# Edge networks and key channels of the second layer computed inside the gather stages of the first

### What is the reference?

```python
# layer 0, run twice (head = src, tail = dst)
def _hop(emb, head, tail, rel_e, W, N):
    a_input = jnp.concatenate([emb[head], emb[tail]], axis=-1)
    e = jnp.sum(a_input @ W * rel_e, axis=-1)
    e = jax.nn.leaky_relu(e, NEG_SLOPE)
    ...                                   # softmax over the edges of a head
    agg = jax.ops.segment_sum(emb[tail] * alpha[:, None], head, num_segments=N)
    return agg + emb

# layer 1: d = 64, s = 8; edge_inv = 64 and edge_sh = 8 values of each edge, of the input alone
def _mlp(x, W1, W2, W3):
    h = jax.nn.gelu(x @ W1)
    h = jax.nn.gelu(h @ W2)
    return h @ W3
def f(W1, W2, W3):
    tp = (x_src[:, :, None] * edge_sh[:, None, :]).reshape(n_edges, d * s)
    out1 = jnp.concatenate([x_src, tp], axis=-1)
    out2 = _mlp(edge_inv, W1, W2, W3)
    return out1 * out2
edge_key = f(Wk1, Wk2, Wk3)
q = node_feat[edge_dst]
k0 = edge_key[:, :d]
k1 = edge_key[:, d:].reshape(n_edges, d, s)
scal = jnp.concatenate([q * k0, jnp.einsum('ed,eds,es->ed', q, k1, edge_sh)], axis=-1)
edge_logit = scal @ W_logit
...                                       # softmax over the edges of a node, then sums of edge values
```

### Which lines change?

- **layer 0's gather stage** now also makes layer 1's per-edge values. Each of its 55 iterations (two gather groups) takes one group of layer 1: it loads 64 x 512 edge inputs, runs both networks' first and second layers, spreads the squared values over 128 partitions with a 0/1 matrix (`pick`), multiplies, and sums the key channels with matmuls against a regrouped `Wk3`. The first pass does 55 groups, the second the other 55. The 128 x 512 result goes to `c.keys` in DRAM and the value network's hidden rows to `c.hidden`.
- The same stage has five buffers for gathered rows in place of two; the gather takes its indices directly from `c.recS` (no copies by ScalarE); the one-hot is made already turned, from positions broadcast by DMA, in bf16, with the table split in three bf16 parts, in place of an fp32 one-hot transposed by TensorE and copied by ScalarE. ScalarE copies an iteration's rows in the iteration after it.
- **layer 1's logits stage** loads `c.keys` and keeps only the gather, the destination rows, one 128 x 512 product, the projection and the store of the gathered rows. The one-hot moves from GpSimd to VectorE. `segment_exp` takes its logits from SBUF, not DRAM.
- **`prepare`** gets a stage `harmonic_rows`, which writes the squared values, transposed and split in three bf16 parts, to DRAM. Positions in DRAM are bf16. The zero fill of `adj` goes in 55 DMAs, not 40.

```diff
         c.x = sb("x", [P, BLOCKS, D])
         c.src_dram = nc.dram_tensor("src_dram", (P, STEPS + U), I32, kind="Internal").ap()
...
+        c.locS_dram = nc.dram_tensor("locS_dram", ((STEPS + U) * P,), BF16, kind="Internal").ap()
+        c.sh2 = nc.dram_tensor("sh2", (4 * QUADS * PARTS * W,), BF16, kind="Internal").ap()
+        c.keys = nc.dram_tensor("keys", (P, STEPS * P), F32, kind="Internal").ap()
+        c.hidden = nc.dram_tensor("hidden", (D, (STEPS + U) * P), F32, kind="Internal").ap()
+        c.loc_dram = nc.dram_tensor("loc_dram", ((STEPS + U) * P,), BF16, kind="Internal").ap()
         c.val_dram = nc.dram_tensor("val_dram", (P, STEPS * 9), F32, kind="Internal").ap()
         c.recS_dram = nc.dram_tensor("recS_dram", (P * STEPS, 4), I32, kind="Internal").ap()
...
+        c.adj = nc.dram_tensor("adj", (P * ITERS * CLEAR, 1), F32, kind="Internal").ap()
         c.entry, c.entryI = c.recS[:, 0:STEPS, 3].bitcast(F32), c.recS[:, 0:STEPS, 0]
         c.table = nc.dram_tensor("table", (NP, 2 * D), F32, kind="Internal").ap()
...
                 def root(ins):
                     ins.then_inc(s_q, 1)
                     dve.wait_ge(s_r, 1)
...
+                dve.wait_ge(s_k, 16 * 10)
+                for b in range(2):
+                    v.link(V.tensor_copy(K3[b * D:(b + 1) * D, 0:4, :],
+                                         wide[b * D:(b + 1) * D, :].rearrange("p (d c t) -> p t c d", c=4, t=2)[:, b, :, :]))
                 v.link(V.tensor_copy(typ[:], c.recS[:, 0:STEPS, 2]))
                 layernorm_relu(v, V, root, c.x, emb, t)
                 v.link(V.tensor_copy(res[:], emb[:]))
...
         for hop in range(2):
-            layer0_tables(nc, c, f"l0t{hop}", emb, T1, RW)
-            layer0_logits(nc, c, f"l0a{hop}", G, L, T1, typ, clear=hop == 0)
+            layer0_tables(nc, c, f"l0t{hop}", emb, t.w, T1, RW)
+            layer0_logits(nc, c, f"l0a{hop}", G, L, T1, typ, K.s, K.w, K3, pick, u, hop)
             segment_exp(nc, c, f"l0e{hop}", L, c.penS, 1)
             with nc.psum_tensor(f"l0ps{hop}", [P, 28, P], F32) as ps:
...
+            v.link(V.tensor_copy(parts[:, :, 0, :], T1[:]))
+            v.link(V.tensor_tensor(T1[:], T1[:], parts[:, :, 0, :], ALU.subtract))
+            v.link(V.tensor_copy(parts[:, :, 1, :], T1[:]))
+            v.link(V.tensor_tensor(parts[:, :, 2, :], T1[:], parts[:, :, 1, :], ALU.subtract))
         @block.sync
         def _(sp):
...
+def layer0_logits(nc, c, name, G, L, T1, typ, W1, W2, K3, pick, u, hop):
...
+            for g in range(GROUPS):
+                y = g % DEEP
+                if g >= DEEP:
+                    pool.wait_ge(s_used, g - DEEP + 1)
+                    pool.wait_ge(s_keep, g - DEEP + 1)
+                for k in range(U):
+                    nc.gpsimd.indirect_dma_start(
+                        out=R[y][:, k, :], out_offset=None, in_=c.table,
+                        in_offset=bass.IndirectOffsetOnAxis(ap=c.recS[:, g * U + k, 1:2], axis=0)).then_inc(s_g[y], 16)
+        @block.sync
+        def _(sp):
+            def source_rows(g, h):
+                sp.wait_ge(s_ht, g + 1)
+                apart(sp, c.s_apart)
+                sp.dma_start(loc[h][:], c.locS_dram[ds(g * W, W)].partition_broadcast(P)).then_inc(s_loc[h], 16)
+            source_rows(0, 0)
+            with sp.Fori(0, ITERS) as i:
+                source_rows(i * RING + 1, 1)
+                source_rows(i * RING + 2, 0)
+                if hop == 0:
+                    sp.dma_start(clear[:, ds(i * CLEAR, CLEAR)].rearrange("p (a f) -> p a f", a=3),
+                                 bc(c.zeros[:, None, 0:CLEAR // 3], [P, 3, CLEAR // 3])).then_inc(s_clear, 16)
+            sp.wait_ge(s_loc[0], 16 * (ITERS + 1))
+            if hop == 0:
+                sp.wait_ge(s_clear, 16 * ITERS)
...
+            def edges(n):
+                e0 = some(nc, ACTIVATION, c.edge0, (base + n) * U, U, E)
+                for k in range(U):
+                    act.dma_start(ea[:, k * P:(k + 1) * P], a["l1_edges"][:, ds(e0[k], P)]).then_inc(s_ea, 16)
+            def harmonics(n):
+                act.dma_start(sh[:], c.sh2[ds((base + n) * (PARTS * W), PARTS * W)].rearrange("(r f) -> r f", r=PARTS)
+                              ).then_inc(s_sh, 16)
+            def keep(i, j, m):
                 for h in range(RING):
...
+                    y, rows = landed(j, m, h)
+                    act.wait_ge(s_g[y], rows)
+                    A.copy(G[:, ds((i * RING + h) * U, U), :], R[y][:, :, 0:D]).then_inc(s_keep, 1)
+            def first_gelu(n):
+                act.wait_ge(s_m1, n + 1)
+                edges(n + 1)
+                A.activation(g1[:], ps_m[:], ACT.Gelu_apprx_tanh).then_inc(s_a1, 1)
+            def second_gelu(n, again):
+                act.wait_ge(s_m2, n + 1)
+                A.activation(gk[:], ps_g[:], ACT.Gelu_apprx_tanh).then_inc(s_a2, 1)
+                if again:
+                    act.wait_ge(s_hs, n * 16)
+                A.activation(gv, ps_v[D:P, :], ACT.Gelu_apprx_tanh).then_inc(s_av, 1)
+            def keep_hidden(n):
+                act.wait_ge(s_av, n + 1)
+                act.dma_start(c.hidden[:, ds((base + n) * W, W)], gv).then_inc(s_hs, 16)
+            def iteration(i, j, m):
+                first = isinstance(i, int) and i == 0
+                if not first:
+                    keep(i - 1, *((j, m - 1) if m else (j - 1, DEEP - 1)))
+                act.wait_ge(s_kd, i + 1)
+                harmonics(i + 1)
+                if not first:
+                    act.wait_ge(s_ks, i * 16)
+                A.copy(kk[:], ps_k[:]).then_inc(s_kc, 1)
+                second_gelu(i + 1, True)
+                act.wait_ge(s_kc, i + 1)
+                act.dma_start(c.keys[:, ds((base + i) * W, W)], kk[:]).then_inc(s_ks, 16)
+                first_gelu(i + 2)
+                keep_hidden(i + 1)
...
         @block.vector
         def _(dve):
             V = nc.vector
...
+            def turned_onehot(h, loads):
+                dve.wait_ge(s_loc[h], loads * 16)
+                V.tensor_scalar(HT[h][:], loc[h][:], c.iota_p[:, 0:1], None, ALU.is_equal).then_inc(s_ht, 1)
+            def outer(i):
+                dve.wait_ge(s_a2, i + 1)
+                for n in range(4):
+                    dve.wait_ge(s_b, i * 4 + n + 1)
+                    V.tensor_tensor(u[:, n, :], ps_b[n % 2][:], gk[:], ALU.mult).then_inc(s_u, 1)
+            def scores(i, j, m, h):
+                g = i * RING + h
+                y, rows = landed(j, m, h)
+                dve.wait_ge(s_s, g + 1)
+                turned_onehot((h + 1) % RING, i + 1 + (h + 1) // RING)
+                v = Chain(dve, s_v, g * 4)
+                v.link(V.tensor_tensor(one[:], bc(c.iota[:, None, 0:D], [P, U, D]),
+                                       bc(typ[:, ds(g * U, U)].unsqueeze(2), [P, U, D]), ALU.is_equal))
+                dve.wait_ge(s_g[y], rows)
+                V.tensor_tensor(S[:], ps_s[h], R[y][:, :, D:], ALU.add).then_inc(s_used, 1)
+                dve.wait_ge(s_used, g + 1)
+                v.link(V.tensor_tensor(S[:], S[:], one[:], ALU.mult))
+                v.link(V.tensor_reduce(e[:], S[:], AX.X, ALU.add))
+                v.link(V.scalar_tensor_tensor(L[:, ds(g * U, U), 0], e[:], 0.2, e[:], ALU.mult, ALU.max))
+            dve.sem_inc(s_ht, RING)
+            turned_onehot(0, 1)
+            def iteration(i, j, m):
+                scores(i, j, m, 0)
+                outer(i)
+                scores(i, j, m, 1)
+            loop(dve, iteration)
         @block.tensor
         def _(pe):
             T = nc.tensor
...
+            def first_layer(n):
+                pe.wait_ge(s_ea, (n + 1) * (16 * U))
+                T.matmul(ps_m[:], W1[:], ea, start=True, stop=True).then_inc(s_m1, 1)
+            def second_layer(n):
+                pe.wait_ge(s_a1, n + 1)
+                for out, b in ((ps_g, 0), (ps_v, D)):
+                    last = T.matmul(out[:], W2[b:b + D, :], g1[b:b + D, :], start=True, stop=True)
+                last.then_inc(s_m2, 1)
+            def spread(i, n, read):
+                if n == 0:
+                    pe.wait_ge(s_sh, (i + 1) * 16)
+                if read or n >= 2:
+                    pe.wait_ge(s_u, i * 4 + n - 1)
+                T.matmul(ps_b[n % 2][:], pick[:, n, :], sh[:], start=True, stop=True).then_inc(s_b, 1)
+            def tiles(x, b):
+                return x.rearrange("p (a b e) -> p b a e", b=2, e=P)[:, b, :, :]
+            def key_rows(i, read):
+                half = W // 2
+                if read:
+                    pe.wait_ge(s_kc, i)
+                pe.wait_ge(s_a2, i + 1)
+                apart(pe, c.s_apart)
+                for b in range(2):
+                    T.matmul(ps_k[b * D:(b + 1) * D, 0:half], K3[b * D:(b + 1) * D, 4, :], tiles(gk[b * D:(b + 1) * D, :], b),
+                             start=True, stop=True)
+                for n in range(4):
+                    if n < 2:
```

(216 more changed lines are left out.)

427 lines of the change are left out of this document (119 added, 308 removed).

### What does the profiler show before the change?

One profiled execution on the slowest core, in us unless ns is written; L12 is line 12 of the kernel. 1 busy time (PEld: TensorE's weight loads), 2 busy tenths in 40 slices (PEclk: granted clock), 3 DMA queues, 4 the chain that ended last, 5 costly groups with the idle time before them and its releaser, 6 DMA issues. The chain is left out here.

```text
span 5408.4 us, 93160 instructions
## 1 busy us (share of the span) xinstructions
PE 3550.8 (66%) x17895; PEld 2378.4 (44%) x17896; DVE 3488.2 (64%) x8341; ACT 1368.3 (25%) x4652; POOL 3158.5 (58%) x3529
## 2 busy tenths in 40 slices
PE   0334434555584555585999999768888886845556
PEld 0233324444474444372444444335555554335555
DVE  8877764444474444475666666589989872156665
ACT  0000001222111222111222222157777761011111
POOL 0277744777505777503777777458888870047774
PEclk9999999999995555596999999789999997978887
DMA  0232223443201111202333433311111115623332
GB/s 21 33 58 55 56 56 112 148 143 93 33 0 44 49 49 49 34 0 71 92 92 93 92 91 93 61 23 33 33 33 32 35 28 212 263 62 78 76 78 44
DMA packets 417606, 371.96 MB, mean 69 GB/s; under 512 B 221295, under 2 KB 333487, under 8 KB 412302
## 3 DMA queue, kind: packets, MB, share of 16 engines
q1 hardware_dynamic: 269454, 282.27, 17.9%
q0 software_dynamic: 83840, 87.88, 9.1%
q10 hardware_dynamic: 64256, 1.13, 0.6%
HBM read 290.07 MB, written 80.89 MB: 69 GB/s over the span
## 5 line engine op out<-in xcount | busy, mean ns | idle before, releaser
L1564 ACT ACTIVATE l1vxs<-l1vxa,l1val 128x64 f32<-128x64 f32 x2640 | 649.0, 395 | 222.8 <-POOL l1vxa L1527 222.8
L1020 POOL DMA_INDIRECT l3aY<-rows,l3src x440 | 428.2, 973 | 472.8 <-POOLq L111 339.0
L559 POOL DMA_INDIRECT l0a1R<-table,l0a1idx x440 | 442.8, 1006 | 341.9 <-ACT l0a1idx L571 233.3
L1905 POOL DMA_INDIRECT recS_dram<-rbuf,idx x416 | 411.1, 988 | 355.0 <-DVE idx L2066 240.0
L559 POOL DMA_INDIRECT l0a0R<-table,l0a0idx x440 | 434.3, 987 | 206.2 <-issue 125.5
L1539 POOL DMA_INDIRECT adj<-l1vent,l1ventI x440 | 438.8, 997 | 121.6 <-issue 115.2
L1270 POOL DMA_INDIRECT l1aR<-rows,l1aidx x444 | 431.2, 971 | 122.1 <-issue 122.1
L1650 PE MATMUL l1vps_s<-l1vY,l1vH 128*128 128x291 f32 x1760 | 493.3, 422 | 0.6 <-DVE l1acc L1598 0.6
L1444 PE MATMUL l1aps_d<-l1K,l1ag 64*128 64x512 f32 x880 | 490.1, 638 | 0.6 <-DVE l1am L1402 0.6
L1402 DVE TENSOR_TENSOR l1am<-l1aps_d,l1sh 128x512 f32<-128x512 f32 x440 | 301.0, 688 | 215.9 <-PE l1aps_d L1444 212.1
L1120 PE MATMUL l3aps_s<-l3aY,l3aH 128*128 128x193 f32 x880 | 245.0, 440 | 243.9 <-DVE l3aY L1058 243.9
(11 more groups left out here) (542 smaller groups left out, 7274.8 us busy)
## 6 DMA issues: line engine op xcount, KB each, us to landing
l2A<-adj SPq DMA_DIRECT2D x39, 1600.0 KB, 14.9
adj<-zeros SPq DMA_DIRECT2D x40, 1000.0 KB, 5.2
l1aloc<-loc_dram SPq DMA_DIRECT2D x111, 256.0 KB, 3.4
l3aloc<-loc_dram SPq DMA_DIRECT2D x111, 256.0 KB
row<-in_src_by_tile SPq DMA_DIRECT2D x106, 256.0 KB
l1aea<-in_l_edges SPq DMA_DIRECT2D x444, 32.0 KB
l_G<-l1aR SPq DMA_DIRECT2D x110, 128.0 KB
l_hidden<-l1ag SPq DMA_DIRECT2D x110, 128.0 KB, 2.3
```

The lines of the kernel that those rows point to most:

```text
L559: nc.gpsimd.indirect_dma_start(out=R[h][:, k, :], out_offset=None, in_=c.table, in_offset=bass.IndirectOffsetOnAxis(ap=idx[h][:, k:k + 1], ...
L1020: nc.gpsimd.indirect_dma_start(out=Y[y][:, k, D:2 * D], out_offset=None, in_=c.rows_flat, in_offset=bass.IndirectOffsetOnAxis(ap=src[:, g ...
L1564: last = A_.activation(view[:, s, :], xa[h][:, k, :], ACT.Copy, scale=val[:, ds(at + k, 1), 1 + s:2 + s].rearrange("p a f -> p (a f)"))
L1905: last = nc.gpsimd.indirect_dma_start(out=c.recS_dram, out_offset=bass.IndirectOffsetOnAxis(ap=idx[h][:, k:k + 1], axis=0), in_=rbuf[h][:, ...
```

### What were the times without the change?

| | |
|---|---|
| time, median of 3 runs | 5448.83 us (5404.5 to 5461.95) |
| the profiled execution's own time | 5410.27 us |
| its span | 5408.4 us |
| granted TensorE clock, mean over the span | 0.886 |
| TensorE busy (share of span) | 3550.8 us (66%) |
| VectorE busy | 3488.2 us (64%) |
| GpSimd busy | 3158.5 us (58%) |
| ScalarE busy | 1368.3 us (25%) |
| main hardware DMA queue | 269,454 packets, 17.9% of 16 engines' span |
| gathers of each gather stage (440 indirect DMAs) | mean 987 ns in the first pass of layer 0, 1006 ns in the second, 971 ns in layer 1 |

### What happened to the run time?

Change in run time: -6.8%.

| | before | after |
|---|---|---|
| time, median | 5443.22 us (4 runs, 5404.5 to 5461.95) | 5061.04 us (4 runs, 5036.66 to 5090.87) |
| ratio | | 0.9316, 95% interval 0.9261 to 0.9372 |
| the profiled execution's own time | 5410.27 us | 5079.86 us |
| its span | 5408.4 us | 5078.1 us |
| granted TensorE clock, mean over the span | 0.886 | 0.826 |

The time fell by 382 us between the medians, 7.0% (6.8% by the ratio in the table).

What follows compares the result with a forecast made beforehand. Gathers were to bound layer 1's logits stage, a serial loop the merged gather stages: 5449 - 398 + 60 + 65 + 30 = 5206 us. It predicted 5205 us, between 5070 and 5370.

Steps and rivals of the forecast that it cites:

- The logits stage loses its matmuls and then runs at the gathers' pace, about 570 us: -398 us.: Layer 1's logits stage: nearly all matmuls leave, gathers bound it at 550 us, about 570 with two buffers; 398 us removed.
- under 3 us given to TensorE and VectorE together: Layer 1's logits stage after the change: work left per group on TensorE and VectorE, against 5.0 us for four gathers.
- TensorE, busy for 967.42 of 968 us, bounds the old stage.: Layer 1's logits stage before the change: it lasts 968 us and TensorE is busy for 967.42 of them.
- The serial loop of a merged iteration takes 11.2 us: +60 us for both hops.: Layer 0's gather stages: key rows, gelu, scores, outer products in series take 11.2 us, 616 us a stage, +60 for both.
- The estimate of TensorE's part ran from 7 to 11 us: Layer 0's merged gather stages: moved work and slot rows on TensorE, 7 to 11 us per iteration of two groups.
- A denser TensorE should raise the clock of the second hop.: Layer 0's second gather pass, at a granted clock of 0.50 before: more TensorE work should rather raise that clock.
- the feared 15.5 us an iteration: Strongest opposite case: both merged stages become TensorE chains of 15.5 us an iteration, 853 us each, total 5680 us.
- Harmonic rows +65, splits, weights and transposes +30.: New serial harmonic rows stage, about 10,750 small packets, +65 us; splits, weight loads and transposes, +30 us.

### Why was the prediction right in direction and too cautious in size?

The main cause of the measured 382 us: layer 1's logits stage fell from 968 to 574 us, because TensorE's network and key channel work and GpSimd's one-hot and product left it together, and the places that they went to had room. In the kernel before, leaving out the outer channels alone was worth 15 us of its logits stage and relieving GpSimd alone 2 us, both together 198 of the 401 that the change took; the rest came with the network matmuls and what else moved, and was not taken apart. In the two gather stages of layer 0 (hop 1 and hop 2) the moved work runs beside gathers that take as long: with it left out of the changed kernel, the two hops shrank by only 57 us together.

- *The logits stage loses its matmuls and then runs at the gathers' pace, about 570 us: -398 us.* It took 574, -394. TensorE's rest came to 3.4 us a group (375.74 us at a granted clock of 0.50), more than the under 3 us given to TensorE and VectorE together, but still less than the gathers' 5. Gathers do pace it: with one of four kept it took 381 us. In the timeline of the changed kernel they follow each other at 1.25 us, with short gaps between groups:

```profile
2905.27 0.94 POOL L1425 DMA_INDIRECT l1aR<-rows,l1src  x1 [0.30 <-issue]
2906.52 0.94 POOL L1425 DMA_INDIRECT l1aR<-rows,l1src  x1 [0.30 <-issue]
...
2907.77 0.94 POOL L1425 DMA_INDIRECT l1aR<-rows,l1src  x1 [0.31 <-issue]
```

  The Trainium skill ("DMA: Bandwidth & Descriptors", section "SWDGE vs HWDGE vs iDMA") says that descriptors of DMAs issued from GpSimd are made in software by one of its cores. The trace agrees in what it can show: each gather holds GpSimd for 0.94 us, and a one-hot of 1.58 us put back into the same queue for each group lengthened the stage by 159 us.

- *TensorE, busy for 967.42 of 968 us, bounds the old stage.* True, but only half: in the kernel before with its outer channels left out the stage took 954 us, with the one-hot and the product moved off GpSimd 967, and with both edits 771. GpSimd's in-order loop, with the loads of positions that it waits for, was a second limit of the same length. The number came out since the change also takes the one-hot and the product from GpSimd, a part of the diff that the prediction does not mention; so far the right size was luck. Had the diff left them there, the sum would have been far off: the one-hot alone, put back on GpSimd in the changed kernel, cost those 159 us.

- *The serial loop of a merged iteration takes 11.2 us: +60 us for both hops.* This term was mis-sized, and it is the step that failed. With one gather of four kept, the chain takes 10.30 us an iteration; with the moved work left out, the gathers take 10.21; the two together 10.49. The stages grew by 12 and 1 us, 13 in place of 60. That holds a second thing that had no term: the rebuilt gather stage, without the moved work, is 15 and 26 us shorter than the old one, and the moved work adds 26 and 27 to it. The estimate of TensorE's part ran from 7 to 11 us, and it was busy for 538 / 55 = 9.8 at a granted clock of 0.81 and 0.83. Handoffs cost little, and I put that down to the order of the work: work of neighbouring iterations lies between them, as the timeline of the changed kernel shows (one iteration from the two halves of the second layer to the same of the next):

```profile
1200.57 1.11 PE L753 MATMUL l0a0ps_g<-l0a0g,l0K 64*128 64x512 f32 x1
...
1200.57 1.11 PE L753 MATMUL l0a0ps_v<-l0a0g,l0K 64*128 64x512 f32 x1
...
1201.94 1.02 PE L748 MATMUL l0a0ps_m<-l0a0ea_gv,l0K 64*128 64x512 f32 x2
...
1202.16 0.60 ACT L667 ACTIVATE l0a0gk<-l0a0ps_g 128x512 f32<-128x512 f32 x1
...
1202.89 0.52 PE L129 MATMUL l0a0ps_s<-l0T,l0a0HT 128*128 x12
...
1208.13 2.74 PE L781 MATMUL l0a0ps_k<-l0u,l0K 128*64 128x256 f32 x12
...
1210.81 1.11 PE L753 MATMUL l0a0ps_g<-l0a0g,l0K 64*128 64x512 f32 x1
```

  While ScalarE makes `gk` (1202.16), TensorE does the next first layer and the slot rows. The two halves of the second layer, on 64 rows each, start at the same 1200.57 and end together. The Trainium skill ("TensorEngine Tiling (Array Packing)", section "Key Properties") says that tiles of the array can run in parallel; the trace agrees, 1.11 us for both.

- *Five buffers* for gathered rows in the hops were taken for granted. They carry the result: with two, and rows still copied out an iteration late, the kernel took 6301.65 us, and a hop some 1198.

- *A denser TensorE should raise the clock of the second hop.* The granted clock rose from 0.50, the lower of its two levels, to 0.81, while that of the first hop fell from 1.00, the upper, to 0.83, and the feared 15.5 us an iteration did not come. The Trainium skill ("TensorE: Matmul & The Clock Gate", section "Part 1: The HAM clock gate") has the clock gated by how busy TensorE has been; the second hop agrees, and the first, denser and yet lower, shows that busy share alone does not foretell a stage's clock.

- *Harmonic rows +65, splits, weights and transposes +30.* The start grew by 57.1 us in all, 47 of them the new stage, and 19 us were saved behind the logits stage. So the 95 us were nearer 38. This and the hops' term make 104 of the 145 us by which the sum of 5206 was too high. Another 20 us were saved between the stages and had no term: 224 to 220 us behind the first hop, 243 to 227 behind the second.

- Layer 1's output stage, which the diff leaves alone, is 41.6 us longer in the trace of the changed kernel, and had no term. The length goes with the granted clock there (0.95 in one trace, 0.63 and 0.50 in the other). Variants of the kernel before were traced with the longer form too, and the changed kernel without the moved work with the shorter. That it changes from one execution of a kernel to the next is inferred from times in two groups about 45 us apart.

### What carries over to other kernels?

An engine that is busy for 99.9% of a stage is not proof that it alone bounds it: add up, for each in-order queue, busy time, issue gaps and the waits that its own loop causes, and look for a second limit of the same length before pricing a relief. Work that depends on inputs alone can be moved under a stage that is paced by GpSimd's gathers: here a chain as long as the gathers (10.30 us for two groups against 10.21) cost 57 us in two stages of 590, and its leaving, together with the one-hot's and the product's move off GpSimd, took 394 from the stage that held it; enough buffers between the two are part of the move, not a detail. Compare like executions stage by stage: a shift of 45 us in code that nobody touched can hide an eighth of a gain.

### What was not expected of the hardware?

- In the kernel before with the outer channels of layer 1's logits stage left out (486 of TensorE's 967 us), the granted clock fell from 0.97 to 0.71 and the remaining 64x512 fp32 matmuls took 879 ns a record, not 606: TensorE's busy time fell only from 967 to 858 us. A lighter TensorE looked nearly as full.
- With TensorE 90% busy the merged stages of the changed kernel ran at 0.81 and 0.83, while a stage at 32% (hop 1 without the moved work, 181 us of 568) was granted 1.00, and the same work in hop 2 0.50.
- The 12 stores of the harmonic rows, 224 KB each in packets of 256 bytes, were issued at 1.44 us apiece and moved about 153 GB/s: 10,752 packets in about 19 us.
